# Variances and shifts of the first stage's drain on VectorE, roots on GpSimd

**Profiler page.** How to read it: one execution, slowest core, us unless ns; L and a number is a source line. 1 busy time by engine, 2 the same in 40 slices (tenths; PEclk the granted TensorE clock), 3 DMA queues, 4 the chain that set the end, 5 groups by cost and what they waited for, 6 DMA issues and landing times.

```text
span 630.8 us, 18592 instructions
## 1 busy us (share of the span) xinstructions
PE 584.1 (93%) x5668; PEld 508.3 (81%) x5668; DVE 437.8 (69%) x2138; ACT 417.7 (66%) x1051; POOL 379.9 (60%) x604
## 2 busy tenths in 40 slices
PE   8999999987899979999978999999779998999993
PEld 5889999964688669999966788878568886989993
DVE  2676778975689969999941534443438887898994
ACT  3586887978889547788623454554269983777881
POOL 5556588996067765888851333432303677477886
PEclk8999999999999979999998999999789999999997
DMA  5872000112244583333150000000012445433320
GB/s 138 247 260 65 2 10 27 35 39 97 57 121 137 144 256 91 103 92 94 52 145 1 18 19 19 18 26 18 27 31 79 137 135 140 115 97 91 94 85 24
DMA packets 59485, 53.36 MB, mean 85 GB/s; under 512 B 9371, under 2 KB 53828, under 8 KB 59068
## 3 DMA queue, kind: packets, MB, share of 16 engines
q1 hardware_dynamic: 52442, 35.67, 21.1%
q0 software_dynamic: 5568, 12.96, 6.0%
q10 hardware_dynamic: 1378, 3.55, 1.5%
HBM read 30.81 MB, written 19.83 MB: 80 GB/s over the span
## 4 chain that ended last, share of the span: by engine, by line
PE 59%; DVE 11%; POOL 10%; issue 8%; DMA 4%; ACT 3%; SPq 2%; ACTq 1%; DVEq 1%; POOLq 0%
POOL x_dram L1581 5%; PE wide L1828 5%; PE wide L1801 5%; PE bank L1814 5%; PE wide L667 4%; PE bank L1633 4%; PE wide L158 2%; DMA early<-late 2%; PE wide L711 2%; PE bank L720 2%; PE wide L1644 2%; PE bank L1262 2%; SPq L1244 2%; PE wide L684 2%; POOL rstd L1574 2%
## 5 line engine op out<-in xcount | busy, mean ns | idle before, releaser
L1633 PE MATMUL bank<-zt,late 128*128 128x128 f32 x624 | 85.0, 278 | 2.7 <-DVE room_f L1702 2.6
L1534 POOL DMA_INDIRECT sorted_dram<-rows_e,pos x64 | 64.2, 1003 | 31.8 <-issue 30.6
L1633 PEld LDWEIGHTS bank<-zt,late 128*128 128x128 f32 x624 | 77.0, 193 | 4.3 <-DVE room_f L1702 4.1
L1574 POOL TENSOR_TENSOR rstd<-var_e,half_neg 128x1 f32<-128x1 f32 x78 | 54.5, 699 | 18.0 <-DVE var_e L1711 15.8
L1644 PE MATMUL wide<-late,room_f 128*128 128x128 f32 x416 | 55.1, 275 | 0.0
L1659 ACT ACTIVATE late<-we 128x512 f32 x80 | 50.5, 631 | 6.6 <-issue 2.5
L1527 POOL TENSOR_TENSOR rstd<-var_m,half_neg 128x2 f32<-128x2 f32 x32 | 23.2, 726 | 50.1 <-DVE var_m L1437 49.2
L1776 POOL TENSOR_TENSOR var_m<-mvs,eps 128x4 f32<-128x4 f32 (+1 forms) x20 | 4.0, 199 | 81.6 <-DVE mvs L1902 81.6
L1644 PEld LDWEIGHTS wide<-late,room_f 128*128 128x128 f32 x416 | 50.6, 192 | 0.4 <-issue 0.4
L1581 POOL DMA_INDIRECT out<-xout,dest x39 | 40.3, 1034 | 11.3 <-issue 11.3
L1581 POOL DMA_INDIRECT x_dram<-xout,dest x39 | 40.1, 1029 | 9.0 <-issue 9.0
(11 more groups left out here) (315 smaller groups left out, 1796.9 us busy)
## 6 DMA issues: line engine op xcount, KB each, us to landing
rows_e<-sorted_dram SPq DMA_DIRECT2D x78, 128.5 KB, 2.1
we<-L_ffn_W SPq DMA_DIRECT2D x16, 256.0 KB
early<-late SPq DMA_DIRECT2D x128, 32.0 KB
rows_e<-y_dram SPq DMA_DIRECT2D x32, 128.0 KB
sorted_dram<-L_attn_a_x ACTq DMA_DIRECT2D x2, 1028.0 KB
y_dram<-grams SPq DMA_DIRECT2D x16, 128.0 KB, 1.8
y_dram<-att_t SPq DMA_DIRECT2D x16, 128.0 KB, 1.8
xa<-x_dram SPq DMA_DIRECT2D x3, 640.0 KB, 6.4
```

The source lines that it names most:

```text
L1534: nc.gpsimd.indirect_dma_start(sorted_dram[n][:, :], bass.IndirectOffsetOnAxis(ap=pos[:, p % 3, t:t + 1], axis=0), pay[:, p % PAYS, t, :], ...
L1574: nc.gpsimd.tensor_tensor(rstd[:, s % 3, 0:1], var_e[:, s % 3, :], half_neg[:, 0:1], ALU.pow).then_inc(g["rstd"], 1)
L1633: last = nc.tensor.matmul(to[:, (m % 2) * P:(m % 2 + 1) * P], we_t[:, c1, m * P:(m + 1) * P], zt[:, c1, 0, 0:P], start=True, stop=True)
```

**Timings so far.**

- median of 3 runs: 633.12 us
- the profiled execution: time, span: 632.57 us, 630.8 us
- mean granted TensorE clock: 0.969
- busy: PE, DVE, ACT, POOL: 93%, 69%, 66%, 60%
- chain that ended last: PE, DVE, POOL: 59%, 11%, 10%
- GpSimd's clear of `k_x` (128x1536, L577): 1.38 us, at 130.80
- VectorE's clear of 128x3072 in a later stage (L1075): 2.62 us

**Computes.**

```python
def linear_attention_block(x):                 # first block
    x = x + linear_attention(x)                # 16 heads of 8, elu + 1 features
    x = layer_norm(x, g1, beta1)
    y = relu(x @ W1 + b1) @ W2 + b2            # 128 -> 512 -> 128
    return layer_norm(x + y, g2, beta2)

x = x + linear_attention_block(_layernorm(x))
x = x + ffn(_layernorm(x))                     # attention over the 16, then 8 experts
x = x + attn_b(_layernorm(x))
x = x + ffn(_layernorm(x))
# layer norm: (x - mean) * (var + 1e-5) ** -0.5 * gamma + beta
```

**Patch.** From body 23 on (`ROOTS_ALONE`) VectorE adds epsilon to the variances after its aggregates and makes the shift at the end of its body; GpSimd makes only the power. The clear of `k_x` at the end of body 24 goes from GpSimd to VectorE.

```diff
+        ROOTS_ALONE = PAIRS + 7
+        def halves_in(i):
+            return slice(0 if i < PAIRS else 2 if i - 7 < PAIRS else 4 if i - 12 < PAIRS else 6,
+                         8 if 0 <= i - 16 else 6 if 0 <= i - 12 else 4 if 0 <= i - 7 else 2)
...
 # VectorE's body, after the aggregates of the third and fourth norm
+                if ROOTS_ALONE <= i < PAIRS + 16:
+                    c, w = i % 3, halves_in(i)
+                    if has(12):
+                        dve.wait_ge(g["n2"], second_of_two(i - 12))
+                    dve.wait_ge(g["n3"], second_of_two(i - 16))
+                    dve.wait_ge(g["rstd"], i)
+                    nc.vector.tensor_scalar_add(var_m[:, c, w], mvs[:, c, w, 1], EPS).then_inc(g["step"], 1)
...
 # VectorE's body, at its end, after the product with g2a
+                if ROOTS_ALONE <= i < PAIRS + 16:
+                    c, w = i % 3, halves_in(i)
+                    after(dve, g["z2"], i - 14 if i - 14 < PAIRS else PAIRS)
+                    after(dve, g["z3"], i - 18)
+                    dve.wait_ge(g["rstd"], i + 1)
+                    nc.vector.scalar_tensor_tensor(out=shift[:, c, w], in0=mvs[:, c, w, 0], scalar=-1.0, in1=rstd[:, c, w],
+                                                   op0=ALU.mult, op1=ALU.mult).then_inc(g["shift"], 1)
+                if i == PAIRS + 8:
+                    dve.wait_ge(g["att"], first_of_two(PAIRS - 1))
+                    nc.vector.memset(k_x[:, :, :, :], 0.0).then_inc(k_cleared, 1)
...
 # GpSimd's body
-                    nc.gpsimd.tensor_tensor(var_m[:, c, w], mvs[:, c, w, 1], eps4[:, w], ALU.add)
-                    nc.gpsimd.tensor_tensor(nmean[:, c, w], mvs[:, c, w, 0], minus4[:, w], ALU.mult).then_inc(g["step"], 1)
+                    if i < ROOTS_ALONE:
+                        nc.gpsimd.tensor_tensor(var_m[:, c, w], mvs[:, c, w, 1], eps4[:, w], ALU.add)
+                        nc.gpsimd.tensor_tensor(nmean[:, c, w], mvs[:, c, w, 0], minus4[:, w], ALU.mult).then_inc(g["step"], 1)
                     pool.wait_ge(g["step"], i + 1)
                     nc.gpsimd.tensor_tensor(rstd[:, c, w], var_m[:, c, w], half_neg[:, w], ALU.pow).then_inc(g["rstd"], 1)
-                    pool.wait_ge(g["rstd"], i + 1)
-                    nc.gpsimd.tensor_tensor(shift[:, c, w], nmean[:, c, w], rstd[:, c, w], ALU.mult).then_inc(g["shift"], 1)
+                    if i < ROOTS_ALONE:
+                        pool.wait_ge(g["rstd"], i + 1)
+                        nc.gpsimd.tensor_tensor(shift[:, c, w], nmean[:, c, w], rstd[:, c, w], ALU.mult).then_inc(g["shift"], 1)
...
-                if i == PAIRS + 8:
-                    pool.wait_ge(g["att"], first_of_two(PAIRS - 1))
-                    clear_k(pool)
```

More of the change, by code:

```diff
@@ L980, in body @@
                 if has(0) or has(7) or has(12) or has(16):
-                    c = i % 3
-                    w = slice(0 if has(0) else 2 if has(7) else 4 if has(12) else 6,
-                              8 if has(16) else 6 if has(12) else 4 if has(7) else 2)
+                    c, w = i % 3, halves_in(i)
                     if has(0):
```

**Forecast.** The prediction took GpSimd as today's limit in the drain, then a serial round of VectorE and GpSimd's root. Delays of 0.9 + 2.4 = 3.3 us, passed on in full, led to 636.3 us, range 633.4 to 638.6.

**Outcome.** Run time went up by 1.8%.

The changed kernel takes 643.01 us (median of four runs, 641.47 to 646.02), the kernel before 632.23 us beside it: 1.018 times as long (95% interval 1.0125 to 1.0239), 10.8 us more. The profiled execution of the changed kernel is its longest run, 646.02 us with a span of 644.3 us.

What follows compares the result with a forecast made beforehand.

Steps and rivals of the forecast that it cites:

- GpSimd sets the end of the drain: Drain of the first stage: GpSimd is never idle from body 23, and the attention's start waits for its last shift, 147.79 us.
- Each of bodies 24 to 27 costs 3.8 us: Drain, serial VectorE-root-VectorE round: 2.5 us first sum to last aggregate, 0.3 for two new operations, 1.0 for the root.
- Four rounds: Drain, bodies 24 to 27: four serial rounds of 3.8 us each, 15.2 us together.
- The clear: Clear of the keys' buffer, now on VectorE: lies in the serial round and costs 1.3 us, half of 2.62.
- Bodies 28 to 31: Tail of the drain: 2.25 us per body (1.17 round, 0.70 root, 0.4), about 9.0 us against 6.5 before.
- Body 24: Drain: VectorE gets on at 125.6 us, after the root of body 23, which starts 0.4 earlier.
- GpSimd's root of body 23: Drain: this root starts 0.4 us earlier than before, at 124.4 instead of 124.80 us.
- The predicted 3.3 us: End of the drain: 0.9 us up to body 27's shift plus 2.4 us in bodies 28 to 31, later than before.
- Nothing behind absorbs it: Behind the drain: the attention starts from the last transposes, so the whole 3.3 us delay stays in the time.

**Why the prediction was too small: the mechanism was right, the round was mis-sized and the clock left out.**

The forecast was 636.3 us, in a range from 633.4 to 638.6: a drain that ends 3.3 us later, and nothing more behind it. Measured were 643.0 us, with a drain that ends 8.1 us later and a slower attention behind it.

**Main cause.** The change costs 10.8 us (643.0 against 632.2 us) because VectorE, in its own program order, now stands at the end of every body (one step of the pipeline) of the drain until GpSimd's root, the power -1/2, is there, while the next root waits for a variance that VectorE makes only afterwards. VectorE waited 7.4 us for roots in the drain, before not at all, and the last shift came 8.1 us later; most of the rest was lost in the attention, at a lower TensorE clock. With that one shift issued a body later in VectorE's order, and nothing else changed, the kernel took 633.9 us, 1.002 times the time before (0.9988 to 1.0057). Who does the work was not the cause; where the wait stands was.

**"GpSimd sets the end of the drain": right, and no gain followed.** GpSimd had no idle time there, and relief did come: its busy time from 120 to 150 us fell from 28.4 to 19.9 us. But it then waited 1.1 to 2.7 us ahead of most roots. Even with the shift issued a body later it still waited 0.4 to 1.6 us for VectorE ahead of each root from body 25 on, and the kernel was no faster than before. Relief for the engine at its limit is worth only what the next limit leaves; here that was VectorE, to which the change gave the work.

**"Each of bodies 24 to 27 costs 3.8 us": the step that failed.** This round of VectorE, root, VectorE was 4.41 us. The prediction added 2.5 us of VectorE's old work, 0.3 us for its two new operations and 1.0 for the root, and nothing for hand-overs (the time from one operation to the start of the one that waits for it). The old work was sized well, with 2.37 us from the first sum to the end of the last aggregate, and 0.03 to the variance. Start to start, the variance to the root then took 0.34 us, the root to the shift 1.16 for a root of 1.03, and the shift to the next sum 0.51: 0.85 for the two new operations where 0.3 was forecast, and 1.16 where 1.0 was. The shift was the worst: it took 0.59 us instead of 0.16, because GpSimd started its next row operation the moment the root was done, and the shift ended with it. With GpSimd made to wait until the shift was through, the shift took 0.16 us and the round 4.11.

The Trainium skill, page "SBUF — State Buffer", section "Who interferes with whom", says that a VectorE instruction with two inputs in SBUF contends with a GpSimd instruction that reads SBUF, that the pair of ports they share is an exclusive lock, and that the order of issue decides who blocks. By that rule the shift, which reads aggregates and roots, waits for a row operation of GpSimd that started ahead of it; the trace agrees, 0.59 us with it and 0.16 us without.

**The terms of the sum.** Four rounds came to 17.6 us instead of 15.2 (+2.4). The clear took 1.6 us with its gap instead of 1.3 (+0.3). Bodies 28 to 31 took 10.25 us (145.66 to 155.91) instead of 9.0 (+1.25), at 2.59 us for the first two rounds instead of 2.25, hand-overs again, and the last shift took 0.58 us beside a GpSimd operation. Body 24 began at 126.5 instead of 125.6 (+0.9): half of that is the long shift, half that GpSimd's root of body 23 began at 124.8 instead of the 124.4 forecast. The predicted 3.3 us plus these 4.85 are the 8.1 us that the last shift came late.

**"Nothing behind absorbs it": right, but something behind added to it.** The prediction took the delay over one to one and gave TensorE's clock no term. In the longer drain TensorE had little to do: busy 0.67 of the 5 us from 150 to 155, and the clock granted from 155 to 160 us was 0.50, its lower level of 1.2 GHz, where it had been 1.00 before. The attention's first projection, a pair of 128x256 matmuls, took 1.19 us instead of 0.67, and the attention 3.2 us longer from first to last key projection. That was the kernel's longest run, with a second fall of the clock inside the attention (0.81 and 0.85 from 170 to 180 us). Two other kernels with a long drain, one with the clear put back on GpSimd and one with GpSimd held until the shift was through, had the first fall alone and lost 1.6 and 1.7 us there. With the 8.4 us by which the attention starts later, that is an estimate of 10.0 to 11.6 us, where the medians differ by 10.8. With idle matmuls in the gaps, and the drain as long as ever, the clock stayed at 1.00, the attention took 53.3 us instead of 54.5 to 56.1, and the kernel 639.3 us. The Trainium skill, page "TensorE: Matmul & The Clock Gate", section "What's actually happening", says that the throttled clock is the default and that activity releases it; the two traces agree.

**The clear.** That it lies in the round was right: it stands between two rounds. But put back on GpSimd alone it gave 0.3 us of the drain and no measurable time (642.2 us): VectorE then waited 0.60 us for TensorE's product, and 0.46 behind that for a cause that no row shows. TensorE was late after 2.4 us of waiting for a sum and at a granted clock of 0.66 from 130 to 135 us (1.00 before). Terms of a chain do not add where another engine stands close behind.

**What to carry to other kernels.**

When an operation moves to an engine that runs ahead, ask first where in that engine's program order its wait will stand: everything behind the wait is held up too, and if the producer needs something from behind it, the two engines take turns. Issue the consumer late, a stage behind the producer; here that was worth 9 us without moving any work. And size such a round by the start-to-start times of hand-overs in the trace, not by durations, and add what a TensorE left idle loses in clock afterwards.

**What the hardware showed that was not expected.**

The shift of 128x4 on VectorE took 0.16 us alone and 0.59 us when GpSimd's 128x256 sum had started just ahead of it. The other way round, a row operation of GpSimd of 128x256 took 2.52 us instead of 0.72 to 0.97 while VectorE ran its 128x1536 clear and the sum behind it (changed kernel, VectorE and GpSimd timelines):

```profile
131.22 1.34 DVE L979 MEMSET early<- 128x1536 f32 x1 [0.27 <-POOL early L988]
132.48 0.35 DVE L870 TENSOR_TENSOR xout<-rows_w,early 128x256 f32<-128x256 f32 x1
```

```profile
130.89 2.52 POOL L988 TENSOR_TENSOR late<-late 128x256 f32<-128x256 f32 x1
```

Beside such a sum alone a row operation took 0.97 us. The long one ended 0.58 us after the sum behind the clear, and 0.59 us after it in two of the other kernels. So most of it goes with the clear, though no run has the clear without a sum behind it.
